# Direction 1's preparation one block later, with its VectorE steps gathered in two places, in a fused token, Mamba and attention kernel

## The edit

The preparation of direction 1 moves back by a block or more on TensorE (x_proj, dt_proj, the transposes of B and dtu, the gate products) and on ScalarE (SiLU, rows, bT, the skip term, the gate copies). On TensorE the steps dt_proj, dt_last and dtu now stand ahead of the wait for the block's scans instead of behind it, and each gate product is spread over two blocks. VectorE does the first softplus step after scan 18, and after scan 19 the second, dt for all 384 channels in one instruction and the first dtu; the other two dtu are one instruction on GpSimd behind its weighing of scans 18 and 19. bT and the first Abs on ScalarE stand between block 9's first and second decay. The cells of the first quarter go out alone, and the first D fetch stands ahead of the C rows and of the cells left. TensorE gets 24 fillers in block 10, where it had 6 in block 11.

```diff
-PE_AT = {'var': 8, 'gate': (9, 11), 'x_proj': 5, 'dt_proj': 6, 'dt_last': 7, 'dtu': (10, 11, 12), 'skip': (15, 20)}
-ACT_AT = {'var': 9, 'gate': (11, 15), 'silu': 5, 'rows': 6, 'first': 7, 'exp': 8, 'log': 9, 'turned': (11, 13, 14), 'dx': (11, 15), 'woutc': 15}
-DVE_AT = {'s1': (15, 16), 's2': 17, 'dt': (19, 21, 23)}
+PE_AT = {'var': 9, 'gate': (12, 15), 'x_proj': 6, 'dt_proj': 8, 'dt_last': 9, 'dtu': (11, 12, 13), 'skip': (15, 20)}
+ACT_AT = {'var': 10, 'gate': (14, 17), 'silu': 6, 'rows': 7, 'first': 9, 'exp': 9, 'log': 9, 'turned': (11, 12, 13), 'dx': (14, 15), 'woutc': 15}
+DVE_AT = {'s1': 18, 's2': 19}
-LOOP_FILL = {8: 6, 11: 6}
+LOOP_FILL = {9: 6, 10: 24}
...
-            return bank(PREP, 128, B * 128, 256 * (i % 2))
+            return bank((PREP, TURN, PREP)[i], 128, B * 128, 256 * (i // 2))
...
# SyncE
+            def cells(q0, q1):
+                for h in range(2):
+                    sp.dma_start(img_diagonal(h, q0, q1), bT[64 * h:64 * h + HALF, 1, q0 * B * STATES:q1 * B * STATES]
+                                 .rearrange("p (x n) -> p x n", n=STATES)).then_inc(s["cells"], 16)
             def img_fetch(q):
-                sp.wait_ge(s["cells"], 32)
+                sp.wait_ge(s["cells"], 64 if q else 32)
...
-            for h in range(2):
-                sp.dma_start(img_diagonal(h), bT[64 * h:64 * h + HALF, 1, :].rearrange("p (x n) -> p x n", n=STATES))\
-                  .then_inc(s["cells"], 16)
+            cells(0, 1)
+            img_fetch(0)
             c_fetch(1, 0)
-            img_fetch(0)
+            cells(1, GROUPS)
             c_fetch(1, 1)
...
# GpSimd
                 if DVE_AT["s2"] in range(k, k + n):
-                    gp.wait_ge(s["s2"], STEPS + 1)
-                for i in range(DK):
-                    if DVE_AT["dt"][i] in range(k, k + n):
-                        gp.wait_ge(s["dtuv"], DK + i + 1)
+                    gp.wait_ge(s["dtuv"], DK + 1)
...
                 weigh(k, n)
+                if DVE_AT["s2"] in range(k, k + n):
+                    gp.wait_ge(s["xcs"], 2 * DK)
+                    gp.tensor_tensor(dtu[:, 1:DK, :, 0:HALF].rearrange("p i h c -> p (i h) c"),
+                                     dt[:, 1, 1:DK, :].rearrange("p i (h c) -> p (i h) c", c=HALF),
+                                     xc[:, 1, 1:DK, :].rearrange("p i (h c) -> p (i h) c", c=HALF), ALU.mult)\
+                      .then_inc(s["dtuv"], 2)
...
# ScalarE
             for m in range(3, BLOCKS):
-                decay(m)
+                if m == ACT_AT["first"]:
+                    decay(m, range(0, 1))
+                    first_steps()
+                    decay(m, range(1, STATES))
+                else:
+                    decay(m)
...
# VectorE
-                if k in DVE_AT["s1"]:
-                    first, last = (0, 2) if k == DVE_AT["s1"][0] else (2, 3)
+                for first, last in ((0, 2), (2, 3)) if k == DVE_AT["s1"] else ():
...
-                    ve.tensor_tensor(dt[:, 1, i, :], spl[:, i, :], spr[:, i, :], ALU.subtract).then_inc(s["dtv"], 1)
-                    ve.wait_ge(s["dtv"], DK + i + 1)
+                    ve.tensor_tensor(flat(dt[:, 1, :, :]), flat(spl[:]), flat(spr[:]), ALU.subtract).then_inc(s["dtv"], DK)
+                    ve.wait_ge(s["dtv"], 2 * DK)
...
-                    ve.tensor_tensor(dtu[:, i, :, 0:HALF], lanes(dt[:, 1, i, :]), lanes(xc[:, 1, i, :]), ALU.mult)\
+                    ve.tensor_tensor(dtu[:, 0, :, 0:HALF], lanes(dt[:, 1, 0, :]), lanes(xc[:, 1, 0, :]), ALU.mult)\
...
# TensorE: dt_proj, dt_last and dtu now ahead of this, before behind it
                     if m != PE_AT["var"]:
                         stay_warm(LOOP_FILL.get(m, 0))
                     pe.wait_ge(s["hs"], 2 * m)
...
-                        if b == 0:
-                            pe.wait_ge(s["ld_winz"], 16)
-                            pe.wait_ge(s["s1"], STEPS + 2)
-                        else:
-                            pe.wait_ge(s["zc"], b)
-                        gate_proj(b)
+                    for k in range(CK):
+                        if m == PE_AT["gate"][b] + k:
+                            if b == 0:
+                                pe.wait_ge(s["ld_winz"], 16)
+                                pe.wait_ge(s["dTd"], 2)
+                            else:
+                                pe.wait_ge(s["zc"], b)
+                            gate_proj(b, (k,))
```

More of the change, by code:

```diff
@@ L198, in times, with img_diagonal @@
             return k // 2 + 1 if k < TURNED else TURNED // 2 + k - TURNED + 1
-        def img_diagonal(h):
+        def img_diagonal(h, q0, q1):
             row = GROUPS * IMG
-            return bass.AP(d_img.tensor, 64 * h * row, [[row + STATES, HALF], [HALF * STATES, GROUPS * B], [1, STATES]])
+            return bass.AP(d_img.tensor, 64 * h * row + q0 * IMG,
+                           [[row + STATES, HALF], [HALF * STATES, (q1 - q0) * B], [1, STATES]])
         def lanes(x):
@@ L507, in _, with first_steps @@
             decay(2, range(1, STATES))
-            for m in range(3, BLOCKS):
-                decay(m)
+            def first_steps():
+                ac.wait_ge(s["bt"], 2 * B)
+                ac.activation(bT[:, 1, :].rearrange("p (q b n) -> p b q n", q=GROUPS, b=B),
+                              bank(TURN, 128, B * NS).rearrange("p (b q n) -> p b q n", q=GROUPS, b=B), ACT.Copy)\
+                  .then_inc(s["bT1"], 1)
+                ac.wait_ge(s["dtp"], DK + 2)
+                ac.wait_ge(s["s2"], STEPS)
+                ac.activation(flat(spe[:, 0:2, :]), bank(PREP, 128, 2 * NT), ACT.Abs).then_inc(s["xabs"], 1)
+            for m in range(3, BLOCKS):
+                if m == ACT_AT["first"]:
[4 more added lines that the diff above has]
+                    decay(m)
                 if m == ACT_AT["silu"]:
@@ L523, in _ @@
                     ac.activation(rows[0:NX, 1, :, 0:HALF], lanes(bank(TURN, NX)), ACT.Copy).then_inc(s["rows1"], 1)
[L524 to L531, removed]
                 if m == ACT_AT["exp"]:
@@ L761, in _ @@
                       .then_inc(s["s2"], 1)
-                if k in DVE_AT["dt"]:
-                    i = DVE_AT["dt"].index(k)
                     ve.wait_ge(s["xlog"], STEPS + 1)
                     ve.wait_ge(s["s2"], STEPS + 1)
-                    ve.tensor_tensor(dt[:, 1, i, :], spl[:, i, :], spr[:, i, :], ALU.subtract).then_inc(s["dtv"], 1)
-                    ve.wait_ge(s["dtv"], DK + i + 1)
+                    ve.tensor_tensor(flat(dt[:, 1, :, :]), flat(spl[:]), flat(spr[:]), ALU.subtract).then_inc(s["dtv"], DK)
+                    ve.wait_ge(s["dtv"], 2 * DK)
                     ve.wait_ge(s["xcs"], 2 * DK)
                     ve.wait_ge(s["dT2"], 1)
-                    ve.tensor_tensor(dtu[:, i, :, 0:HALF], lanes(dt[:, 1, i, :]), lanes(xc[:, 1, i, :]), ALU.mult)\
+                    ve.tensor_tensor(dtu[:, 0, :, 0:HALF], lanes(dt[:, 1, 0, :]), lanes(xc[:, 1, 0, :]), ALU.mult)\
                       .then_inc(s["dtuv"], 1)
@@ L916, in in_proj, with gate_proj @@
                 return last
-            def gate_proj(b):
-                for k in range(CK):
+            def gate_proj(b, ks):
+                for k in ks:
                     last = mm(gate_bank(b), cenA[0:CP, k, b * T:(b + 1) * T], win[:, k, DI:2 * DI], k == 0, k == CK - 1)
-                last.then_inc(s["zp"], 1)
+                if CK - 1 in ks:
+                    last.then_inc(s["zp"], 1)
             def x_proj(d, bk, order, ns=range(DK)):
@@ L1122, in _ @@
                         x_proj(1, TURN, range(DK), (2,))
+                    if m == PE_AT["dt_proj"]:
+                        pe.wait_ge(s["rows1"], 1)
+                        turn_b(1)
+                        for i in range(2):
+                            dt_proj(1, i, bank(PREP, 128, NT, i * NT))
+                    if m == PE_AT["dt_last"]:
+                        pe.wait_ge(s["bT1"], 1)
+                        dt_proj(1, 2, bank(TURN))
+                    if m in PE_AT["dtu"]:
+                        i = PE_AT["dtu"].index(m)
+                        if i == 0:
+                            pe.wait_ge(s["lnT"], 1)
+                        if i == 2:
+                            pe.wait_ge(s["dTd"], 1)
+                        pe.wait_ge(s["dtuv"], DK + i + 1)
+                        for b in range(B):
+                            last = pe.transpose(turned_bank(i)[:, 128 * b:128 * (b + 1)],
+                                                dtu[:, i, 2 * b:2 * b + 2, :].rearrange("p h c -> p (h c)"), ident)
+                        last.then_inc(s["turn"], 1)
                     if m != PE_AT["var"]:
@@ L1130, in _ @@
                     turn_u(2, TURN, 256).then_inc(s["turn"], 1)
[L1131 to L1138, removed]
                 if m == PE_AT["var"]:
@@ L1143, in _ @@
                 for b in range(B):
-                    if m == PE_AT["gate"][b]:
-                        if b == 0:
```

(7 more changed lines are left out.)

## The computation

```python
def _one_direction(xz, conv_w, conv_b, x_proj_w, dt_w, dt_b, A_log, D):
    xin, z = (xz[:, :d_inner], xz[:, d_inner:])          # d_inner = 384
    xc = silu(_causal_depthwise_conv(xin, conv_w, conv_b))
    x_dbl = einsum('bdl,cd->bcl', xc, x_proj_w)
    dt_r, Bm, Cm = x_dbl[:, :12], x_dbl[:, 12:28], x_dbl[:, 28:]
    dt = softplus(einsum('brl,dr->bdl', dt_r, dt_w) + dt_b)
    # 16 states: h = h * exp(dt * A) + dt * B * u ; y = sum over states of h * C
    y = _selective_scan(xc, dt, -exp(A_log), Bm, Cm, D)
    return y * silu(z)

out_f = _one_direction(xz, ...)                 # direction 0
out_r = _one_direction(xz[:, :, ::-1], ...)     # direction 1
out = einsum('bdl,od->blo', out_f + out_r[:, :, ::-1], out_proj_w)
```

## Where the time went without the edit

| | before |
|---|---|
| median time | 105.86 us |
| time of the profiled execution | 106.11 us |
| its span on the slowest core | 104.2 us |
| busy: TensorE, VectorE, ScalarE, GpSimd | 87%, 74%, 71%, 60% |
| granted TensorE clock | 1.0 on seven cores, 0.999 on one |
| ScalarE, four decays of a block | 1.60 us |
| ScalarE, one gate copy (`zT<-ps,rstdT`) | 0.56 us |
| VectorE, one `dt` step and one `dtu` step of direction 1 | 0.53 and 0.40 us |
| VectorE idle in direction 0's second half | 0.57 (for the decays), 0.80 (for TensorE), 0.40 us (for exp) |
| longest pieces of the chain that ended last | L897 on TensorE 47%, scans 7%, D fetch 6%, cells to HBM 6%, weighing 6% |

### One profiled run, no edit

The page is one execution under the profiler, slowest core; times in us unless marked ns, Lnnn a source line. Parts: engine busy times, 40 slices in busy tenths (PEclk is TensorE's granted clock), DMA queues, the critical chain, the costliest instruction groups (busy, mean ns, idle before and its releaser), DMA issues.

```text
span 104.2 us, 2320 instructions; the slowest of 8 cores (102.2 to 104.2 us)
## 1 busy us (share of the span) xinstructions
PE 90.3 (87%) x856; PEld 65.5 (63%) x856; DVE 77.2 (74%) x131; ACT 73.8 (71%) x182; POOL 62.1 (60%) x60
## 2 busy tenths in 40 slices
PE   4969997998989799998959988888888889999790
PEld 1356794574458576783736677677676677859380
DVE  0002289799999977899997999999999943568721
ACT  4000775799999998999995999999990013866640
POOL 7700694412589999974666799999999800400000
PEclk9999999999999999999999999999999999999999
DMA  2989950039792000298898600000000000000002
GB/s 51 196 219 268 241 111 24 27 88 272 294 353 81 0 6 6 5 45 85 200 328 190 237 7 0 0 0 6 0 0 6 0 0 0 0 6 0 0 6 71
DMA packets 5442, 8.94 MB, mean 86 GB/s; under 512 B 2246, under 2 KB 4297, under 8 KB 5174
## 3 DMA queue, kind: packets, MB, share of 16 engines
q1 hardware_dynamic: 5318, 8.69, 35.0%
q10 hardware_dynamic: 112, 0.09, 0.3%
HBM read 7.62 MB, written 1.16 MB: 84 GB/s over the span
## 4 chain that ended last, share of the span: by engine, by line
PE 49%; DMA 17%; DVE 14%; POOL 7%; issue 6%; ACT 3%; SPq 1%; DVEq 0%; POOLq 0%
PE ps L897 47%; DVE hs L736 7%; DMA D<-d_img 6%; POOL hc L392 6%; DMA d_img<-bT 6%; DMA early<-in_wtok 6%; ACT dA L442 1%; DVE prob L876 1%; POOL D L377 1%; DVE ps L667 1%; PE ps L963 1%; PE ps L1160 1%; DVE nmax L847 1%; DVE zT L784 1%; PE ps L1177 0%
## 5 line engine op out<-in xcount | busy, mean ns | idle before, releaser
L736 DVE TENSOR_TENSOR_SCAN hs<-dA,ps 128x456 f32<-128x456 f32 x48 | 49.0, 1083 | 2.3 <-PE ps L897 1.7
L392 POOL TENSOR_TENSOR hc<-hs,cbc 128x912 f32<-128x912 f32 (+1 forms) x25 | 45.4, 1828 | 6.5 <-DVE dtu L771 2.7
L442 ACT ACTIVATE dA<-dt,negA 128x226 f32<-128x226 f32 x96 | 37.2, 474 | 0.0
L897 PE MATMUL ps<-D,early 57*128 57x228 f32 x192 | 30.8, 397 | 5.6 <-DVE hs L736 3.5
L897 PEld LDWEIGHTS ps<-c,hc 64*114 64x114 f32 (+1 forms) x360 | 17.9, 132 | 5.9 <-POOL hc L392 1.7
L897 PE MATMUL ps<-c,hc 64*114 64x64 f32 (+1 forms) x360 | 20.4, 223 | 1.2 <-POOL hc L392 0.7
L897 PEld LDWEIGHTS ps<-D,early 57*128 57x128 f32 x192 | 14.6, 185 | 10.7 <-DVE hs L736 6.3
L897 PE MATMUL ps<-warm 128*128 128x512 bf16 (+1 forms) x34 | 8.9, 387 | 1.3 <-POOL warm L326 1.3
L377 POOL TENSOR_TENSOR D<-eye,bT 128x456 f32<-128x456 f32 x4 | 3.8, 946 | 6.6 <-DVE dtu L718 6.6
L351 POOL TENSOR_TENSOR D<-c 128x512 f32<-128x512 f32 (+1 forms) x4 | 3.6, 930 | 6.7 <-DMA c<-in_c 6.7
L472 ACT ACTIVATE sq<-cenA 96x228 f32<-96x228 f32 x2 | 0.7, 384 | 8.8 <-DVE cenA L649 8.8
(11 more groups left out here) (172 smaller groups left out, 135.2 us busy)
## 6 DMA issues: line engine op xcount, KB each, us to landing
cbc<-c_rows SPq DMA_DIRECT2D x2, 1368.0 KB, 9.5
cbc<-c_rows SPq DMA_DIRECT2D x2, 456.0 KB, 6.9
d_img<-blank SPq DMA_DIRECT2D x1, 912.0 KB, 11.7
D<-d_img SPq DMA_DIRECT2D x4, 228.0 KB, 10.7
early<-in_wtok SPq DMA_DIRECT2D x2, 288.0 KB, 4.9
win<-in_win SPq DMA_DIRECT2D x2, 288.0 KB, 7.4
wqk<-in_wqk SPq DMA_DIRECT2D x1, 312.0 KB
wout<-in_wout SPq DMA_DIRECT2D x1, 288.0 KB, 7.0
```

The source lines that it names most:

```text
L392: gp.tensor_tensor(o.rearrange("p (b n t) -> p b n t", b=n, t=T), x.rearrange("p (b n t) -> p b n t", b=n, t=T), c, ALU.mult).then_inc(s[" ...
L442: ac.activation(dst[:, n, :, lo:hi], bt(dt[:, d, i, :])[:, :, lo:hi], ACT.Exp, scale=negA[:, d, i, q * STATES + n:q * STATES + n + 1]).the ...
L736: ve.tensor_tensor_scan(o, a, b_, 0.0, op0=ALU.mult, op1=ALU.add).then_inc(s["hs"], 1)
L897: return pe.matmul(o, w, x, start=start, stop=stop, **kw)
```

## A guess before measuring

VectorE and GpSimd together bound direction 1, ScalarE close behind; ScalarE's later decays make block 16 scan about 1.9 us later, less 0.2 us of GpSimd lag: +1.7 us, 107.5 us, range 104.8 to 109.3.

## Measured

Change in run time: +5.2%.

The kernel with the change takes 111.75 us (median of 4 runs, 111.18 to 111.87), the kernel before 105.80 us beside it: ratio 1.0525, 95% interval 1.0482 to 1.0569. The forecast was 107.5 us with a range up to 109.3.

A forecast was written before the change was run, and what follows sets the result against it.

The forecast's parts named there:

- VectorE bound, and block 16 held by ScalarE's decays: Direction 1: VectorE and GpSimd bind; ScalarE needs 8.2 to 8.4 us from third dtu copy to block 16's decays, ending 67.4.
- The end of block 11: VectorE, direction 1's start: saved dt and dtu steps plus early idle let block 11 end at 54.5 to 55, not 55.83.
- the three early idle times of VectorE: VectorE idle of 0.57, 0.80 and 0.40 us, counted towards block 11 ending earlier.
- The way from block 11's end to the third copy's end: TensorE's inputs, additions and half a gate product follow block 11's scans (about 55); third dtu copy ends about 59.1.
- the forecast's own sum: Block 16 scans about 1.9 us later, less 0.2 us that GpSimd lagged: +1.7 us, 107.5 us.
- The D wait as a gain: Start of direction 1: the 1.16 us wait for the first D cells goes, as their fetch no longer queues with C rows.
- the 24 fillers as a delay: TensorE: the dtu transposes come one block later, behind 24 fillers, and ScalarE waits in order for each; no separate size given.
- The rival named in the prediction: Direction 1 starts as VectorE and GpSimd allow, GpSimd's block 12 at 58.0: 104.2 us; faster by over 1% given 0.18.

## Afterwards

### Why the prediction was wrong: the right wait, too small a delay, and no clock

**The main cause.** The change makes each of direction 1's three dtu transposes (TensorE) and their copies (ScalarE) in the very block before it is needed, puts half a gate product of TensorE between them, and moves the skip term and a gate copy of ScalarE behind them. VectorE then stands idle 1.37, 1.36 and 1.56 us ahead of blocks 13, 14 and 16, 4.29 us in all, where the kernel before scanned direction 1 without a gap. The stretch from block 10's first scan (scan 20) to block 16's takes 16.65 us for it, against 13.76 on a core of before that did not wait for D, although two pairs of VectorE's steps, 0.9 us each, have gone from it. With 0.8 us that scan 20 itself comes later, and 0.1 behind block 16, that makes 3.8 us at full clock. With 12 more fillers (matmuls that only keep TensorE busy), which keep the clock at 1.000 on seven cores, the changed kernel took 109.59 us, 1.032 (1.0245 to 1.0394) of the kernel before. With these fillers that stretch took 16.66 us; with the skip term also back in its old block 15.90, with the third copy also beside the second 14.73, and with the gate products two blocks later 13.75, against 13.76 before the change. That last kernel, with the second D quarter fetched in time, took 106.87 us. The second cause is the clock. Where it fell it cost a core 1.5 to 3.1 us of that stretch (18.2 to 19.70 for 16.65), and keeping it gave back 2.2 of the 6.0 us.

**VectorE bound, and block 16 held by ScalarE's decays: right.** The prediction said that from the end of the third copy to the end of block 16's decays ScalarE needs 8.2 to 8.4 us, because the skip term and a gate copy now stand there. On a core at full clock it was 8.2 us (58.87 to 67.1), with no pause. So this step was right by its mechanism and its size. The skip term, 1.1 us of it, is worth less than its length: put back alone, with the fillers in, it brought block 16 0.8 us nearer to scan 20 and cost 0.2 us behind it. The medians, 109.59 and 108.39 us, lie 1.2 us apart, but that this is so near to 1.1 is luck.

**The end of block 11: the mis-sized term.** The prediction had the third dtu copy end 0.3 us later than before (59.1 for 58.84). Counted from the first scan it is 1.26 us later: 34.46 us (58.87 less 24.41) for 33.20 (58.84 less 25.64). The failed step is "block 11 can end at about 54.5 to 55 instead of 55.83", a gain of 0.8 to 1.3 us. It was nothing: block 11 ended 30.16 us after the first scan, where the kernel before had 30.19. That the core shown reads 54.57 is luck, as its first scan came 1.23 us earlier. The prediction took the three early idle times of VectorE (0.57, 0.80 and 0.40 us) as gone. They only took other places (0.67, 0.46, 0.25 and 0.54 us in the stretch up to scan 19). The second softplus step, dt and dtu, all ahead of scan 20 now, take 2.20 us there instead of 1.65. Together that makes scan 20 0.8 us later, measured from the first, and it eats up the pair of dt and dtu steps that is saved inside block 11. The other saved pair stood behind block 11, so it could bring forward only block 12. The way from block 11's end to the third copy's end was right: 4.1 to 4.6 us by the prediction, 4.30 us measured. With block 11's end right, the forecast's own sum gives block 16 2.9 us later instead of 1.9, which is what the full-clock core shows (42.74 for 39.87 from the first scan). The time would then be 108.5 us. Of what is left to 109.59, 0.8 us are the point that follows.

**The D wait as a gain: too much taken from one core.** The prediction gave back the 1.16 us that TensorE waited for the first D cells, read on the slowest core, and counted from that core's times. There scan 20 to block 16 took 14.57 us, on a core without the wait 13.76. The DMA part of the change alone (the first quarter of the cells and its fetch ahead of the C rows), put on the kernel before, took 105.74 us, ratio 1.0004 (0.9966 to 1.0041). Five of eight cores had not waited for D at all; their direction 1 began at once after the dtu steps. The first quarter of the cells, two stores of 1.8 KB, went out at 42.97 on a full-clock core, and its fetch, which waits for them, at 45.09, 2.1 us later. By the Trainium skill, page "DMA: Bandwidth & Descriptors", section "Anatomy of one DMA — SWDGE (gpsimd) path", a DMA issued by GpSimd has a fixed cost of about 2.0 us whatever its size. These stores are issued by SyncE, and the trace agrees with that size.

**The clock: not in the sum at all.** The prediction counted the 24 fillers as a delay and looked at no new idle time of TensorE. The change put one in: TensorE waits 0.90 us for VectorE's first softplus step, then does products of one column, and on six of eight cores the granted clock fell to the 1.2 GHz level within 2 us of the wait's end, for 3 to 7 us. With 12 more fillers in that wait no core's clock fell there, and the time fell by 2.2 us. The 24 fillers are what holds the clock later: without them TensorE idled 1.51 us, the clock fell on four cores for over 8 us and the kernel took 113.62 us. By the Trainium skill, page "TensorE: Matmul & The Clock Gate", section "HAM oscillation — how this bites in real kernels", a wait between groups of matmuls can drop the array to its lower clock, so that the next group starts slow. The traces here agree in kind, but its example has waits of 3 to 5 us, and here 0.90 us was enough with thin products behind it.

**The rival named in the prediction** had ScalarE and TensorE early enough for direction 1 to start when VectorE allows, at 104.2 us. Block 12 did: it started 30.16 us after the first scan, 1.7 us earlier than on the slowest core of before and 0.9 us earlier than on one that had not waited for D. But blocks 13, 14 and 16 lost 4.29 us again. Here an early start of the first block of the stage was worth nothing, as the inputs of the next ones were still to be made.

**What stays open.** The 0.8 us ahead of scan 20 (convolution, SiLU and x_proj one block later, and the whole dt step before it) were read from the traces and not taken apart by a run. The late second D quarter, which held single cores as soon as the clock was kept, was read on one or a few cores of each kernel, so how much of the 2.2 and 1.2 us in the medians it hides or adds is not known. Nor was it tried whether the kernel with 106.87 us would reach 105.8 with the gate copies in other blocks.

### What to carry to other kernels

Count a delayed preparation by the last of its pieces, not the first: list what each in-order engine still has to do between that piece and the first block that can't wait, and check that no idle slot ahead of it was emptied, as ScalarE's was when the skip term left block 11. When work moves, list the new waits of TensorE also, since a wait of 0.9 us with thin products behind it cost over 2 us through the clock, and 12 small fillers bought 2.2 of them back. When a chain gets faster, look up the deadlines of the DMAs beside it: the second D quarter was in time only as long as the scans were late.

### What the runs showed of the hardware that was not expected

- The clock's fall did not need a long idle time. A wait of 0.90 us followed by 0.96 us of one-column products was enough on six of eight cores; with 0.22 us of wait and the same products none of the eight fell there (one fell over 15 us later, behind a wait of 2.05 us). Equal instructions at equal distances kept the clock on cores 3 and 6 and lost it on the others, so one core's trace does not tell whether a kernel is safe.
- The time at the lower level differed from core to core: mean clocks of 0.969 and 0.984 in one execution, with spans of 110.0 and 107.5 us.
- The wait for D differed as much. In one execution, with the same order of DMAs, six cores waited 0.99 to 4.79 us for the same fetch and two not at all.
